# The experts' stage in half tiles of 64 rows, with products in quadrants of the array

## The edit

Each expert's list is cut into full tiles of 128 rows and, at its end, one or two halves of 64 rows. The table has 160 entries of one half each, so there are 80 tiles of 128 rows in 20 groups: in the first 8 groups both halves of a tile follow one another in one list, and in the other 12 each half has its own entry, its own load, keys and values. The values are held twice, on partitions 0 to 63 and 64 to 127, and VectorE copies those that a group needs to a fixed place. Hidden products of two tiles go to the two halves of the output's partitions; output products read 64 rows of the array, and in the last 12 groups write 64 partitions. Hidden and output banks, transposed tokens and hidden values have two sets each, the transposes run two groups ahead, and the outputs of a group come one group later. All loops are unrolled, and the two remaining fills of unused rows by blocks (four before) come ahead of the first send. The plan's arithmetic for 160 entries is left out below, as are removed lines that the listing above shows.

```diff
+HALF = P // 2
+SLOT_TILES = (2 * N // HALF + NE) // 2
 MIN_FULL = (2 * N - NE * (P - 1)) // P
 GROUP = 4
 NB = 4
 BLK = 8
 LN_EPS = 1e-5
-PB = NE * (P // BLK) // P
+PB = NE * (HALF // BLK) // P
...
-        values_s = sb("values_s", [HID, NE, C])
+        values_s = sb("values_s", [P, NE, C])
...
-        uT = prob.rearrange("p b j v -> p b (j v)")[:, 0].rearrange("p (k a n) -> p k a n", k=GROUP, a=CH)
-        kk = k_s[:, 0].rearrange("p g j v -> p (g j v)").rearrange("p (b k a n) -> p b k a n", b=2, k=GROUP, a=CH)
-        hT = k_s[0:HID, 1].rearrange("p g j v -> p (g j v)").rearrange("p (b k n) -> p b k n", b=2, k=GROUP)
+        uT = prob.rearrange("p b j v -> p b (j v)").rearrange("p b (k a n) -> p b k a n", k=GROUP, a=CH)
+        kk = k_s.rearrange("p b g j v -> p b (g j v)").rearrange("p b (k r a n) -> p b k r a n", k=GROUP, r=2, a=CH)
+        hT = q_s[:, 0].rearrange("p t w h -> p (t w h)").rearrange("p (b k n) -> p b k n", b=2, k=GROUP // 2)
+        vv = rows.rearrange("p t r n -> p (t r n)")[:, 0:4 * GROUP * C // 2].rearrange(
+            "p (b k r n) -> p b k r n", b=2, k=GROUP // 2, r=2)
...
-        H_p = [bank[2 + q][0:HID, 0:2 * P].rearrange("p (k n) -> p k n", k=2) for q in range(2)]
-        Y_p = [bank[6 + q][:, :].rearrange("p (k n) -> p k n", k=2) for q in range(2)]
+        H_p = [bank[2 + b][:, 0:2 * P].rearrange("p (k n) -> p k n", k=GROUP // 2) for b in range(2)]
+        Y_p = [[bank[i + side][:, :].rearrange("p (k n) -> p k n", k=GROUP // 2) for side in range(2)] for i in (6, 4)]
...
+        GROUPS = SLOT_TILES // GROUP
+        FULL_GROUPS = MIN_FULL // GROUP
+        def parts(n):
+            return 1 if n < FULL_GROUPS else 2
+        def rows_loaded(n):
+            return 16 * GROUP * sum(parts(m) for m in range(n % NB, n + 1, NB))
+        def sent_before(n):
+            return 16 * GROUP * (n // NB)
+        def side_of(k):
+            return slice((k % 2) * HID, (k % 2 + 1) * HID)
+        def entries(n):
+            return bass.ds(n * 2 * GROUP, 2 * GROUP)
...
-                    sp.dma_start(values_s[:, :, :], values).then_inc(ld_keys, 16)
+                    for side in range(2):
+                        sp.dma_start(values_s[side * HID:(side + 1) * HID, :, :], values).then_inc(ld_keys, 16)
...
+            starts = [sp.alloc_register(f"start{k}") for k in range(2 * GROUP)]
+            def load_group(n):
+                start = loaded(sp, starts, sched_i[0:1, 1, entries(n)], NE * CAP)
+                if n >= NB:
+                    sp.wait_ge(T_mm, 2 * (n - NB) + 2)
+                    sp.wait_ge(cols_out, 2 * (n - NB) + 2)
                 for k in range(GROUP):
...
+                    if parts(n) == 1:
+                        sp.dma_start(xin[:, n % NB, k, :], slots_d[bass.ds(start[2 * k], P), :]).then_inc(ld_rows[n % NB], 16)
+                    else:
+                        for r in range(2):
+                            sp.dma_start(xin[r * HALF:(r + 1) * HALF, n % NB, k, :],
+                                         slots_d[bass.ds(start[2 * k + r], HALF), :]).then_inc(ld_rows[n % NB], 16)
+            for n in range(GROUPS):
+                if n == FULL_GROUPS:
+                    sp.wait_ge(pads_done, 16 * (PB + PR))
+                load_group(n)
...
+            def send_group(n):
+                pool.wait_ge(cols_out, 2 * n + 2)
                 for k in range(GROUP):
...
+                    pool.wait_ge((y_out_a, y_out_v)[k % 2], 2 * n + k // 2 + 1)
                     g.indirect_dma_start(
...
+                        out=pair_d, out_offset=bass.IndirectOffsetOnAxis(ap=dest[:, n % NB, k:k + 1], axis=0),
+                        in_=yb[:, n % NB, k, :], in_offset=None,
+                        bounds_check=2 * N - 1, oob_is_err=False).then_inc(y_sent[n % NB], 16)
+            for c in range(PB):
+                fill_block(c)
+            for n in range(GROUPS):
+                send_group(n)
...
+            def transposed(n):
                 for q in range(2):
...
+                    act.wait_ge(T_mm, 2 * n + q + 1)
+                    if n >= 2:
+                        act.wait_ge(H_mm, n - 1)
+                    a.activation(uT[:, n % 2, 2 * q:2 * q + 2], T_p[q], ACT.Copy).then_inc(T_out, 1)
+            def weighted(n):
+                after(act, y_sent[n % NB], sent_before(n))
+                act.wait_ge(cols_out, 2 * n + 2)
+                act.wait_ge(Y_mm, n + 1)
+                for k in (0, 2):
+                    a.activation(yb[:, n % NB, k, :], Y_p[n % 2][0][:, k // 2, :], ACT.Copy,
+                                 scale=wgt[:, n % NB, k:k + 1]).then_inc(y_out_a, 1)
+            experts = [act.alloc_register(f"keys_expert{k}") for k in range(2 * GROUP)]
+            def keys_copied(n):
+                expert = loaded(act, experts, sched_i[0:1, 0, entries(n)], NE - 1)
+                if n >= 2:
+                    act.wait_ge(H_mm, n - 1)
                 for k in range(GROUP):
...
+                    for r in range(parts(n)):
+                        done = a.activation(kk[:, n % 2, k, r], keys_s[:, :, bass.ds(expert[2 * k + r], 1), :].rearrange(
+                            "p a e n -> p a (e n)"), ACT.Copy)
                 done.then_inc(keys_out, 1)
...
             act.wait_ge(sched_out, 1)
...
+            act.wait_ge(ld_keys, 48)
+            keys_copied(0)
+            for n in range(2):
+                transposed(n)
+            for n in range(GROUPS):
+                if n + 1 < GROUPS:
+                    keys_copied(n + 1)
+                if n + 2 < GROUPS:
+                    transposed(n + 2)
+                if n >= 1:
+                    weighted(n - 1)
+            weighted(GROUPS - 1)
...
+            def hidden(n):
+                dve.wait_ge(H_mm, n + 1)
+                if n >= 2:
+                    dve.wait_ge(Y_mm, n - 1)
+                v.tensor_scalar(hT[:, n % 2], H_p[n % 2], 0.0, None, ALU.max).then_inc(hid_out, 1)
+            def columns(n):
+                dve.wait_ge(ld_rows[n % NB], rows_loaded(n))
+                after(dve, y_sent[n % NB], sent_before(n))
+                v.tensor_copy(dest[:, n % NB, :], xin[:, n % NB, :, ID].bitcast(I32)).then_inc(cols_out, 1)
+                v.tensor_copy(wgt[:, n % NB, :], xin[:, n % NB, :, WEIGHT]).then_inc(cols_out, 1)
+            def weighted(n):
+                after(dve, y_sent[n % NB], sent_before(n))
+                dve.wait_ge(cols_out, 2 * n + 2)
+                dve.wait_ge(Y_mm, n + 1)
+                for k in (1, 3):
+                    v.tensor_scalar(yb[:, n % NB, k, :], Y_p[n % 2][1][:, k // 2, :], wgt[:, n % NB, k:k + 1], None,
+                                    ALU.mult).then_inc(y_out_v, 1)
+            experts = [dve.alloc_register(f"values_expert{k}") for k in range(2 * GROUP)]
+            def values_copied(n):
+                expert = loaded(dve, experts, sched_i[0:1, 0, entries(n)], NE - 1)
+                if n >= 2:
+                    dve.wait_ge(Y_mm, n - 1)
+                for k in range(GROUP):
+                    for r in range(parts(n)):
+                        done = v.tensor_copy(vv[side_of(k), n % 2, k // 2, r, :],
+                                             values_s[side_of(k), bass.ds(expert[2 * k + r], 1), :].rearrange(
+                                                 "p e n -> p (e n)"))
+                done.then_inc(values_out, 1)
+            dve.wait_ge(ld_keys, 48)
+            for i in range(4):
+                dve.wait_ge(scattered[i], 2 * 16 * (NT // 4))
+            values_copied(0)
+            columns(0)
+            for n in range(GROUPS):
+                hidden(n)
+                if n + 1 < GROUPS:
+                    columns(n + 1)
+                if n >= 1:
+                    weighted(n - 1)
+                if n + 1 < GROUPS:
+                    values_copied(n + 1)
+            weighted(GROUPS - 1)
...
+            def transposes(n):
+                pe.wait_ge(ld_rows[n % NB], rows_loaded(n))
+                for q in range(2):
+                    if n >= 1:
+                        pe.wait_ge(T_out, 2 * (n - 1) + q + 1)
+                    for k in (2 * q, 2 * q + 1):
+                        for a in range(CH):
+                            mm = m.transpose(T_p[q][:, k % 2, a, :], xin[:, n % NB, k, a * P:(a + 1) * P], ident[:, :])
+                    mm.then_inc(T_mm, 1)
+            def hidden(n):
+                pe.wait_ge(T_out, 2 * n + 2)
+                pe.wait_ge(keys_out, n + 1)
+                if n >= 2:
+                    pe.wait_ge(hid_out, n - 1)
+                width = P // parts(n)
+                for two in range(GROUP // 2):
+                    for r in range(parts(n)):
+                        tokens = slice(r * width, (r + 1) * width)
+                        for a in range(CH):
+                            for k in (2 * two, 2 * two + 1):
```

(171 more changed lines are left out.)

59 lines of the change are left out of this document (8 added, 51 removed).

## The program it belongs to

```python
sel = sigmoid(xt @ expert_sel.T)
sel_val, sel_idx = top_k(sel, 2)
w = zeros((T, 32)).at[arange(T)[:, None], sel_idx].add(sel_val)
h = relu(einsum('td,edh->teh', xt, keys))       # keys (32, 256, 64)
out = einsum('teh,te,ehv->tv', h, w, values)    # values (32, 64, 256)
```

## Where the time went without the edit

| | before |
|---|---|
| time, median of 3 runs | 531.59 us |
| the profiled execution: its time, its span | 535.19 us, 533.4 us |
| PE busy, share of the span | 457.6 us, 86% |
| POOL busy, share of the span | 356.7 us, 67% |
| DVE busy, share of the span | 354.7 us, 67% |
| ACT busy, share of the span | 207.0 us, 39% |

### Profiler output for the unedited kernel

One profiled execution on the slowest core, in us unless ns is written; L12 is line 12 of the kernel. 1 busy time (PEld: TensorE's weight loads), 2 busy tenths in 40 slices (PEclk: granted clock), 3 DMA queues, 4 the chain that ended last, 5 costly groups with the idle time before them and its releaser, 6 DMA issues.

```text
span 533.4 us, 11376 instructions
## 1 busy us (share of the span) xinstructions
PE 457.6 (86%) x3533; PEld 364.4 (68%) x3534; DVE 354.7 (67%) x969; ACT 207.0 (39%) x461; POOL 356.7 (67%) x545
## 2 busy tenths in 40 slices
PE   9899999999999999999999998889999999960000
PEld 5678878888777888777878786538888888840000
DVE  3878899899969899958887795443433343330465
ACT  2325344353335344334444342215565555520000
POOL 5455677888857888865787887744777777777000
PEclk9999999999889999979998998899999999995555
DMA  6970011311111111101111110147786655300799
GB/s 232 315 156 12 21 41 41 115 45 52 36 35 32 51 41 51 32 32 41 51 32 49 41 41 21 59 122 236 260 252 206 213 177 171 111 24 0 245 384 316
DMA packets 43684, 58.57 MB, mean 110 GB/s; under 512 B 7596, under 2 KB 37694, under 8 KB 43101
## 3 DMA queue, kind: packets, MB, share of 16 engines
q1 hardware_dynamic: 30928, 35.01, 22.7%
q0 software_dynamic: 8352, 18.72, 9.8%
q10 hardware_dynamic: 4352, 4.20, 2.2%
HBM read 34.87 MB, written 29.85 MB: 121 GB/s over the span
## 4 chain that ended last, share of the span: by engine, by line
PE 65%; POOL 8%; issue 7%; DMA 7%; DVE 6%; SPq 4%; ACT 2%; POOLq 0%; DVEq 0%
PE bank L1051 21%; PE bank L1129 8%; PE bank L1121 8%; PE bank L1078 5%; PE E L1112 5%; DMA xc_or_xin<-expert_outputs 3%; PE E L989 3%; PE bank L1036 3%; PE bank L962 3%; PE bank L1033 3%; POOL expert_outputs L546 2%; SPq L406 2%; PE bank L1034 2%; PE bank L939 2%; DMA sels<-selT 2%
## 5 line engine op out<-in xcount | busy, mean ns | idle before, releaser
L1051 PE MATMUL bank<-vT,prob 128*128 128x256 f32 x512 | 127.2, 405 | 1.8 <-POOL prob L508 1.8
L546 POOL DMA_INDIRECT expert_outputs<-vT,dest x96 | 94.6, 985 | 37.4 <-issue 21.9
L1051 PEld LDWEIGHTS bank<-vT,prob 128*128 128x128 f32 x512 | 100.5, 201 | 17.8 <-POOL prob L508 2.6
L469 POOL DMA_INDIRECT slot_rows<-rows,slot x64 | 69.2, 1081 | 14.8 <-POOL rows L517 9.2
L508 POOL TENSOR_TENSOR prob<-prob,ginv 128x1024 f32<-128x1024 f32 x32 | 61.2, 1913 | 0.0
L912 DVE TENSOR_SCALAR vT<-bank,wgt 128x256 f32<-128x256 f32 x48 | 21.0, 480 | 50.0 <-PE bank L1129 50.0
L718 DVE TENSOR_REDUCE gmax<-E 128x32 f32<-128x1024 f32 x32 | 39.2, 1225 | 18.4 <-PE E L989 18.3
L461 POOL TENSOR_SCALAR rstd<-mv 128x1 f32<-128x1 f32 x64 | 14.9, 233 | 51.9 <-DVE mv L805 32.7
L1129 PE MATMUL bank<-values_s,k_s 64*128 x192 | 47.8, 389 | 0.0
L1121 PE MATMUL bank<-prob,k_s 128*64 128x128 f32 x384 | 47.0, 276 | 0.3 <-ACT prob L634 0.3
L1121 PEld LDWEIGHTS bank<-prob,k_s 128*64 128x64 f32 x384 | 41.3, 137 | 8.2 <-issue 8.2
(11 more groups left out here) (172 smaller groups left out, 951.9 us busy)
## 6 DMA issues: line engine op xcount, KB each, us to landing
xc_or_xin<-slot_rows SPq DMA_DIRECT2D x96, 129.0 KB
xt<-x_tok SPq DMA_DIRECT2D x32, 128.0 KB, 2.2
vT<-expert_outputs SPq DMA_DIRECT2D x16, 256.0 KB, 8.8
xc_or_xin<-expert_outputs SPq DMA_DIRECT2D x16, 256.0 KB, 8.8
out<-t ACTq DMA_DIRECT2D x16, 256.0 KB, 5.9
xc_or_xin<-x_cm SPq DMA_DIRECT2D x3, 1024.0 KB, 10.1
keys_s<-keys SPq DMA_DIRECT2D x1, 2048.0 KB, 14.4
values_s<-values SPq DMA_DIRECT2D x1, 2048.0 KB, 24.5
```

Of the source, the lines that this page charges most:

```text
L469: g.indirect_dma_start(out=slots_d, out_offset=bass.IndirectOffsetOnAxis(ap=slot[:, t % 4, r:r + 1], axis=0), in_=rows[:, t % 4, r, :], in ...
L546: g.indirect_dma_start(out=pair_d, out_offset=bass.IndirectOffsetOnAxis(ap=dest[:, gr, k:k + 1], axis=0), in_=yb[:, gr, k, :], in_offset=None,
L1051: mm = m.matmul(av_p, pr[:, j, :], vT[:, b % 2, j, :], start=(j == 0), stop=(j == KB - 1))
```

## Measured

Run time went down by 0.99%.

The changed kernel takes 526.27 us (median of 17 runs, 521.89 to 531.87), the kernel before 530.98 us in the same rounds (17 runs): a ratio of 0.9901, with a 95% interval of 0.9872 to 0.9929. The gain of 4.7 us is there, but it is less than a quarter of the forecast's 21.5 us, and the time lies outside the range.

A forecast was written before the change was run, and what follows sets the result against it. GpSimd's indirect sends, 1.29 us each and 5.16 per group, were taken as the bound; 16 sends less (20.6 us) and fills in idle time (5.2), against a 3 to 4 us later start, gave 531.6 - 21.5 = 510 us, range 503 to 524.

The forecast's parts named there:

- 16 sends less: GpSimd's sends in the experts' stage: 80 instead of 96, at 1.29 us each, save 20.6 us.
- a later start: Ahead of the first send: second group's load, transposes and hidden product, and a longer plan, cost 3 to 4 us.
- Products in quadrants: TensorE in the experts' stage: products overlap, as 32 small energies' products took 1.09 us together; no effect on the end.
- GpSimd as the limit of all 20 groups: Experts' stage: four sends of 1.29 us make 5.16 us per group; 80 sends take 103 us.
- The rival that was named: Last 12 groups: VectorE's work or copies slowing sends hold groups at 6.6 us; time 533 us; no separate chance given.
- The two fills of unused rows: GpSimd ahead of the first send: remaining fills go into time spent waiting for first outputs, saving 5.2 us more.
- The tail behind the last landing: Sums and stores after the experts' stage: claimed to stay unchanged.
- its last landing: End of GpSimd's sends: starting at about 368.5, the last lands near 474 us instead of 494.9.

## Afterwards

### Why the prediction was wrong

**What was right.** The forecast said that before the change the end of the experts' stage was set by GpSimd's 96 indirect sends at 1.29 us, and not by TensorE, and that 16 sends less would be worth some 21 us, a later start counted in. The trace before bears out the first: from 365.10 to 492.78 us a send or a fill starts every 1.29 us, while TensorE's last output product ends at 470.9:

```profile
468.97 1.94 PE bank L1129 x8
```

The direction held too: 526.3 us against 531.0. Products in quadrants of TensorE's array overlapped, as the attention's small products had promised, and a group of full tiles fell from 4.83 us of TensorE to 3.13. With SyncE relieved (one load per tile instead of two), the sends took 104.4 us from the first start to the last landing, where the forecast had 105.5.

**The step that failed: GpSimd as the limit of all 20 groups.** The forecast held TensorE, GpSimd and VectorE against one another at 5.16 us per group and left out SyncE, whose DMA issues no share of busy time counts. The change makes eight loads of 64 rows out of four of 128 in 12 of the 20 groups. In the changed kernel such a load holds SyncE's queue for 0.65 us (0.47 of it the DMA instruction), and with the registers a group takes 6.47 us, over the sends' 5.16. That is the main cause of 526.3 us instead of 510: the queue runs without a wait for 77 us, and TensorE, the copies and, behind the tenth group, the sends follow it. With one load per tile instead of two, and the same bytes, the kernel took 518.45 us instead of 526.27, and the stretch of the sends 104.4 us instead of 113.4. In the other direction, when the queue had to start on the half tiles 5.3 us later, the stage became 4.5 us longer, though its first send came 3.8 us earlier. The trace before showed that there was little room: full tiles' loads start 0.52 us apart there (354.00, 354.55, 355.07) and the registers ahead of them take 0.7 us, so eight loads make an estimated 4.9 us per group, just under 5.16. That a load of half the rows takes longer to issue than one of a full tile could not be read there, and why it does was not looked into. Nor was it tried to issue half of these loads from another engine's queue, which would test the same cause with all rows in place.

The Trainium skill has a rule close to this case in "DMA: Bandwidth & Descriptors", section "Rules for kernel authors": two transfers to the two halves of the partitions gain nothing, since both use the same engines, and one transfer of 128 partitions is to be used. The runs agree in what comes of it, 526.27 us with two loads and 518.45 with one, but not in the reason: the DMA engines have room (a share of 0.55 from 396 to 444 us, and 0.66 with one load), and the price is 0.65 us of the queue for each load. Nor can the rule be followed here as it stands, since the two halves start at different rows of the lists. The Trainium skill also lists, in "Perfetto Trace Analysis", section "What "DMA-bound" means", an issuing engine whose track is solid with DMA slices as a limit of its own. Here, from 377 to 454 us, the DMA instructions fill 49.4 us of SyncE's 77, and registers and the steps between them the rest, without a wait.

**The rival that was named had the right size and the wrong engine.** The prediction's strongest way to the other side was VectorE at 6.6 us per group, by eight copies of 0.42 us. That SyncE's 6.47 lies so near to 6.6 is chance. The copies took 0.325 us each, VectorE was busy 31.4 of the 48 us from 396 to 444, and with half of the copies left out the kernel took 526.23 us, and its sends 111.8 us instead of 113.4. The sends were not slowed either: 990 ns each against 985.

**The start.** The forecast had 3 to 4 us more before the first send; it was 10.8 us more (25.4 against 14.65). TensorE waits 6.06 us for the loads of the second group, which it now transposes ahead of the first group's products; ahead of the first group it waited 0.86. While it waited the granted clock fell: it is 0.50 from 358 to 364 us, the lower level of 1.2 GHz, and the first transposes and products behind the wait take 1.97 and 1.98 us instead of 1.09 each. The two fills of unused rows, which GpSimd issues as indirect DMAs and the forecast put into free time at no cost, are a part of that wait, since they move at the time of these loads. With the fills ahead of the sends the wait was 6.06 us, 6.89 with half of the copies and 3.98 with one load per tile, though these two leave the first groups' loads as they are; with the fills behind the first sends it was 2.40, and 0.91 with one load per tile as well. At 2.40 us the transposes behind it took 1.09 us, and the first send came 3.8 us earlier. What is left of the wait was not taken apart. The late start is real in the trace, but it was not worth what it looks like. With one load per tile, where the sends are the limit, moving the fills changed nothing (517.65 against 518.45 us), because they then cost their 2.6 us among the sends; with two loads per tile, where SyncE is the limit, it made the stage 4.5 us longer.

**The sum.** From the start of the last scatter to the last landing the forecast had 123.5 us, and it was 138.8. Of the 15.3 us missing, 7.9 lie between the first send and the last landing, where one load per tile gives back 9.0, and 7.4 ahead of the first send. With one load per tile the whole is 127.8 us: 11.0 of the 15.3 are back, 2.0 of them ahead of the first send, where TensorE's wait was shorter in that execution. The 4.3 that stay missing lie at the start, and moving the fills did not bring them. The tail behind the last landing is unchanged, 38.6 us, as forecast. The forecast's 21.5 us itself lies between its two workings: its terms give 22.3 (20.6 for 16 sends less, 5.2 for fills put into free time, less some 3.5 for the later start), its last landing 20.9 (at 474 us instead of 494.9).

### What to carry to other kernels

When a change cuts tiles into smaller pieces, count the DMA issues per group on the queue that issues them, with the time from one issue to the next in the trace, and put that beside the engines: the shares of busy time don't show it. A queue that waits for buffers before (28 us in 14 waits here) can become the one that is waited for, and then a gain on another engine, or at the start, is worth nothing: here half of the copies less and a first send 3.8 us earlier brought none. Work put into an engine's idle time is free only if its traffic, and what waits for that traffic, are idle too.

### What was not expected of the hardware

- A load of half the rows holds the issuing queue longer: 468 ns for 64 rows (64.5 KB), 333 ns for 128 rows (129 KB), both medians of the DMA instruction in the changed kernel, with the address from a register.
- Reading eight table entries into registers takes 0.53 us on SyncE's queue, 0.55 on ScalarE's and 0.60 on VectorE's (medians in the changed kernel), for each group.
- An indirect send takes 0.985 us on GpSimd (the median in each of the six kernels here) and, where its output is there, 0.30 us to the next, whether VectorE copies values beside it or not.
